# A second norm made by VectorE alone, and sums copied one unit earlier

## What was changed

VectorE subtracts the mean and multiplies by the scale in one operation, then multiplies by the root and adds the bias in a second. GpSimd's two operations for scale and bias go; it only adds the residual. In this attention ScalarE copies a unit's sums in the last slot of the next unit rather than in the first slot of the unit after that, and the ReLU moves from slot 6 to slot 7.

```diff
                     for u in range(ntu):
-                        if u == 0 and behind(at, 2) is not None:
+                        if dot and u == 0 and behind(at, 2) is not None:
                             flip(behind(at, 2))
+                        if not dot and u == ntu - 1 and behind(at, 1) is not None:
+                            flip(behind(at, 1))
                         if exists(at):
                             copy(at, u)
...
                 if (lag, s) == (4, 0):
+                    dve.wait_ge(DL.sem, DL.at(jj, "aggr2"))
+                    v.scalar_tensor_tensor(t[:, :], t[:, :], n2.mv[:, 0:1], rows["g2"][:, :], ALU.subtract, ALU.mult).then_inc(DL.sem, 1)
+                    dve.wait_ge(DL.sem, DL.at(jj, "gain2"))
                     dve.wait_ge(PL.sem, PL.at(jj, "rstd2"))
-                    v.tensor_scalar(z[:, :], t[:, :], n2.mv[:, 0:1], n2.rs[:, 0:1], ALU.subtract, ALU.mult).then_inc(DL.sem, 1)
+                    v.scalar_tensor_tensor(z[:, :], t[:, :], n2.rs[:, 0:1], rows["be2"][:, :], ALU.mult, ALU.add).then_inc(DL.sem, 1)
...
                 if what == "outer":
                     pool.wait_ge(DL.sem, DL.at(jj, "norm2"))
-                    pool.tensor_tensor(z[:, :], z[:, :], rows["g2"][:, :], ALU.mult).then_inc(PL.sem, 1)
-                    pool.wait_ge(PL.sem, PL.at(jj, "g2"))
-                    pool.tensor_tensor(z[:, :], z[:, :], rows["be2"][:, :], ALU.add).then_inc(PL.sem, 1)
-                    pool.wait_ge(PL.sem, PL.at(jj, "be2"))
                     wait_alone(pool, s_late[tp], (th + 1) * 16)
                     pool.tensor_tensor(z[:, :], z[:, :], x_late[tp][:, :], ALU.add).then_inc(PL.sem, 1)
...
-                if (lag, s) == (4, 6):
+                if (lag, s) == (4, 7):
                     act.wait_ge(DL.sem, DL.at(jj, "norm3"))
                     nc.scalar.activation(r2[tp][:, 0:D], x2[tp][:, :], ACT.Relu).then_inc(AR.sem, 1)
```

More of the change, by code:

```diff
@@ L1505, in make @@
         DV = Steps(sem("dve_post"), ["lo", "hi", "stats1", "aggr1", "g1", "be1"])
-        DL = Steps(sem("dve_late"), ["res2", "stats2", "aggr2", "norm2", "stats3", "aggr3", "norm3"])
+        DL = Steps(sem("dve_late"), ["res2", "stats2", "aggr2", "gain2", "norm2", "stats3", "aggr3", "norm3"])
         AC = Steps(sem("act_post"), ["yT"])
@@ L1512, in make @@
         PO = Steps(sem("pool_post"), ["eps1", "rstd1"])
-        PL = Steps(sem("pool_late"), ["eps2", "rstd2", "g2", "be2", "outer", "eps3", "rstd3"])
+        PL = Steps(sem("pool_late"), ["eps2", "rstd2", "outer", "eps3", "rstd3"])
         n_w = 11
```

## The program it belongs to

```python
y = _gat(x, edge_index, W, a_src, a_dst, gat_b)
y = _layernorm(y + x, ln1_g, ln1_b)
f = gelu(y @ W1 + b1) @ W2 + b2
return _layernorm(f + y, ln2_g, ln2_b)     # the second norm, with scale and bias
...
x = _layernorm(x + layer(x), axis=-1)      # the outer residual and the third norm
```

## The kernel as it stood

| what | value |
|---|---|
| median of 3 runs | 3894.78 us (3892.41 to 3898.09) |
| the profiled execution | 3897.6 us, its span 3895.8 us |
| TensorE, VectorE, ScalarE, GpSimd busy in the span | 95%, 59%, 52%, 14% |
| one tile of the second pass, by the start of VectorE's masked sum (L1141), 2419.09 to 2439.07 us | 19.98 us |
| mean of VectorE's norm with mean and root (L1602) | 413 ns |
| mean of GpSimd's scaling (L1620), bias (L1622) and residual (L1625) | 734, 3065 and 833 ns |
| ScalarE's copy of sums (L1037), ReLU (L1673) | 280 and 409 ns |

### Its profile

One profiled execution on the slowest core, in us unless ns is written; L12 is line 12 of the kernel. 1 busy time (PEld: TensorE's weight loads), 2 busy tenths in 40 slices (PEclk: granted clock), 3 DMA queues, 4 the chain that ended last, 5 costly groups with the idle time before them and its releaser, 6 DMA issues. The chain is left out here.

```text
span 3895.8 us, 69915 instructions
## 1 busy us (share of the span) xinstructions
PE 3707.3 (95%) x27529; PEld 2887.6 (74%) x27530; DVE 2282.9 (59%) x4502; ACT 2042.1 (52%) x3736; POOL 535.1 (14%) x599
## 2 busy tenths in 40 slices
PE   6999979999999999599999999889999999999999
PEld 3666647677777667487777777678888888888887
DVE  8999936556555655499999999500012221004665
ACT  3555546676666666499998999500001110003554
POOL 1000001111111111100005666500000000000000
PEclk9999979999999999799999999899999999999999
DMA  2555562332332332633343333153433333333332
GB/s 95 230 222 218 233 237 99 96 110 90 114 111 90 114 99 83 158 132 113 119 173 103 113 113 113 52 217 129 145 130 137 139 138 136 126 128 143 138 137 72
DMA packets 177364, 520.60 MB, mean 134 GB/s; under 512 B 54321, under 2 KB 141878, under 8 KB 143926
## 3 DMA queue, kind: packets, MB, share of 16 engines
q1 hardware_dynamic: 174534, 509.49, 37.6%
q10 hardware_dynamic: 2544, 7.08, 0.6%
HBM read 354.22 MB, written 162.29 MB: 133 GB/s over the span
## 5 line engine op out<-in xcount | busy, mean ns | idle before, releaser
L1850 PE MATMUL t_acc<-t_r,t_ct 128*128 128x256 f32 (+1 forms) x3750 | 857.9, 381 | 20.7 <-DMA t_r<-d_r 15.9
L1030 ACT ACTIVATE a_sm<-a_p_t 128x1024 f32<-128x1024 f32 (+1 forms) x800 | 667.3, 834 | 388.8 <-PE a_p_t L968 383.5
L1850 PEld LDWEIGHTS t_acc<-t_r,t_ct 128*128 128x128 f32 x3750 | 702.1, 191 | 115.8 <-DMA t_r<-d_r 16.9
L968 PE MATMUL a_p_t<-ident,a_sm 128*128 128x128 f32 x5000 | 701.0, 280 | 37.5 <-ACT a_sm L1024 25.4
L982 PE MATMUL a_p_o<-a_sm,a_v 128*64 128x128 f32 x10000 | 700.0, 279 | 28.2 <-ACT a_sumT L1037 27.4
L1024 ACT ACTIVATE a_sm<-a_sm,a_negm 128x1024 f32<-128x1024 f32 (+2 forms) x600 | 702.1, 1170 | 40.4 <-DVE a_negm L1090 40.1
L968 PEld LDWEIGHTS a_p_t<-ident,a_sm 128*128 128x128 f32 x5000 | 562.0, 143 | 213.2 <-issue 201.8
L982 PEld LDWEIGHTS a_p_o<-a_sm,a_v 128*64 128x64 f32 x10000 | 555.5, 137 | 206.5 <-issue 106.0
L1110 DVE CUSTOM_DVE_ANT_0 a_sm<-a_p_s,sh_rows 128x400 f32<-128x400 f32 x800 | 427.4, 571 | 424.5 <-PE a_p_s L954 408.1
L954 PE MATMUL a_p_s<-sh_a_bc,a_q 64*128 64x400 f32 x1600 | 397.1, 556 | 27.4 <-DMA sh_rows<-d_logs 21.7
L1131 DVE SCALAR_TENSOR_TENSOR a_sm<-sh_a_bc,sh_al 128x3125 f32<-128x3125 f32 x100 | 346.3, 3463 | 25.2 <-PEq L52 20.6
(11 more groups left out here) (248 smaller groups left out, 3690.8 us busy)
## 6 DMA issues: line engine op xcount, KB each, us to landing
t_ct<-d_ct SPq DMA_DIRECT2D x74, 1600.0 KB, 6.7
sh_rows<-d_full SPq DMA_DIRECT2D x50, 1600.0 KB, 7.1
d_logs<-logs SPq DMA_DIRECT2D x25, 1664.0 KB, 7.0
sh_rows<-d_logs SPq DMA_DIRECT2D x25, 1664.0 KB
d_ct<-ct SPq DMA_DIRECT2D x25, 1600.0 KB, 5.3
d_full<-sh_rows SPq DMA_DIRECT2D x25, 1600.0 KB, 5.9
t_ct<-d_full SPq DMA_DIRECT2D x25, 1600.0 KB, 6.9
t_x<-d_x SPq DMA_DIRECT2D x75, 128.0 KB, 6.6
```

Source lines behind the costliest of these rows:

```text
L968: m = nc.tensor.transpose(p_t[u % 2][:, i * P:(i + 1) * P], sm[buf][:, a * P:(a + 1) * P], ident[:, :])
L1030: nc.scalar.activation(sm[buf][:, a_row[u] * P:a_row[u + 1] * P], p_t[u % 2][:, 0:turns[u] * P], ACT.Copy).then_inc(s_copy, 1)
L1850: m = self.nc.tensor.matmul(self.acc[t % 2][:, 0:width], self.ct[t % 3][:, a * P:(a + 1) * P], rows[:, a, 0:width], start=a == 0, stop=a = ...
```

## Timing with the edit

The kernel needs nearly the same time, 0.17% less.

The changed kernel takes 3887.9 us (median of 16 runs, 3883.1 to 3894.8); the kernel before, run beside it, takes 3894.5 us (16 runs, 3889.2 to 3903.0). The ratio is 0.9983, with a 95% interval of 0.9975 to 0.9990: 6.6 us faster, between 3.9 and 9.7 us.

The account below looks back on a forecast made before the run. Two loops at nearly one rate, TensorE with ScalarE and VectorE, bound the second attention's second pass; VectorE binds afterwards. Tiles 3.5, lead about 1 and drain 1.5 us make 6 us off 3894.8: 3889 us, range 3881 to 3896.

Parts of the forecast that it names:

- The earlier copy takes about 0.6 us from the loop of TensorE and ScalarE: Second pass: ScalarE copies sums before the last weights, the division and the moved ReLU, shortening its loop by about 0.6 us.
- VectorE's loop falls by 0.17 us a tile, 3.5 us in all: Second pass, 21 tiles: 0.33 us back from the residual addition, against a norm ending 0.1 to 0.15 us later.
- The first residual addition: VectorE, second pass: without GpSimd's bias addition running into it, it falls from 0.61 us towards its twin's 0.28, giving 0.33.
- VectorE's wait for that root: Second norm, second pass: the first new operation fits into the 0.77 us wait, which shrinks to about 0.3.
- GpSimd's residual meets the masked sum as the scaling did: Second pass: GpSimd's residual addition still meets VectorE's large masked sum, at the same cost as the scaling.
- The feared way to the other side: GpSimd's small addition kept out another 0.48 us; VectorE's loop grows 0.25 us a tile, kernel 3899 us; slower: 0.08.
- The drain gives 1.5 us: Drain: VectorE's 7.9 us of waits for GpSimd shrink, mostly hidden behind the down projection; 1.5 us counted, the last tile's.
- a lead of 1 us once: Second pass: once VectorE binds, TensorE's loop eats a lead of about 1 us, once.
- Nothing ahead of the steady tiles: Stretch before the second pass's steady tiles: the forecast names no gain there; its 6 us has no term for it.

## Review

### Why the prediction was right

**The main cause.** Two loops ran side by side at one rate, 19.98 us a tile: VectorE's own, and that of TensorE and ScalarE waiting for each other. Each part of the change shortens one of them. With the norm moved alone, VectorE went at 19.83 us for a while and was then held at 19.99 us by its buffers, while ScalarE's copies of sums kept to 19.98 us; with the copy moved alone those copies came every 19.30 us for three tiles, until VectorE held them at 19.98 us and ScalarE waited 0.5 us a tile for it; with both the tile is 19.84 us. From the first second norm to the last score operation that took 386.3 us down to 383.3. The rest of the gain is what TensorE and ScalarE caught up once, 1.9 us, and a shorter chain of the last tile, 1.2 us. The kernel went from 3894.5 to 3887.9 us; 3889 us had been forecast, with a range of 3881 to 3896.

**The earlier copy takes about 0.6 us from the loop of TensorE and ScalarE, but VectorE then binds.** Right. That loop fell from 19.98 to 19.30 us, by 0.68 us, as long as it had not caught up with VectorE. TensorE's wait for copied sums fell from 0.86 to 0.19 us a tile, of which the tile got 0.14; the rest came back as other waits, of ScalarE for VectorE (5.4 us in 300 us, none before) and of TensorE for ScalarE's copied weights (from 4.2 to 9.1 us). Cutting GpSimd's residual addition to one column, which shortens VectorE's masked sum by 0.35 us, shortened the tile by 0.36 us.

**VectorE's loop falls by 0.17 us a tile, 3.5 us in all.** The mechanism was right, the size a little off: 0.14 us and 3.0 us. The first residual addition gave back 0.32 us as forecast (0.61 to 0.29 us). The norm, however, ended 1.40 us after the score operation instead of 1.17, 0.23 later and not 0.10 to 0.15, partly because GpSimd's root took 0.66 us instead of 0.57 while VectorE's new operation ran. So VectorE's wait for that root stayed at 0.53 us and did not shrink from 0.77 to the 0.3 us forecast.

**GpSimd's residual meets the masked sum as the scaling did.** Right: the masked sum took 3.77 us before and after, and 3.42 us once that addition had one column. The Trainium skill, "SBUF — State Buffer", section "Who interferes with whom", says that an operation of VectorE with two inputs in SBUF and a GpSimd operation that reads SBUF exclude each other, and that the one that comes second waits until the first is done. The trace agrees: GpSimd's small addition, 0.22 us when alone, took 3.36 us behind the score operation of 3.46 us, and the bias addition 3.78 us behind the masked sum.

**The feared way to the other side, GpSimd kept out for another 0.48 us.** It did not come: the small addition ended 0.07 us after the score operation before and after the change, although VectorE's next operation followed at once.

**The drain gives 1.5 us, and a lead of 1 us once.** The lead was the term most mis-sized. The prediction meant by it how far TensorE and ScalarE trail VectorE before they are held by it. They caught up for four tiles, three at 19.30 us and one at 19.52 against VectorE's 19.84, which makes 1.9 us. The last tile's own chain, from its down projection's sum to its ReLU, fell from 7.0 us (2522.0 to 2529.0 us) to 5.8 (2514.1 to 2519.9), so 1.2 us. Both show up in the drain, which fell from 72.8 to 64.3 us. Of these 8.5 us an estimated 5.5 were TensorE at the half clock in the profile of the kernel before; the 3.0 us left stand against 1.9 and 1.2 measured, and 2.5 forecast.

**Nothing ahead of the steady tiles.** Right for the change, as far as the runs show. That stretch fell from 446.0 to 444.5 us, but the difference is one wait of VectorE, 1.62 us, for a buffer that TensorE frees at the start of the attention, and the wait was over before the first copy of sums. Without it the stretch is 444.1 to 444.5 us in all the kernels. The wait was 0.86 to 2.33 us in the three profiles with the copy at its old place and 0 to 0.15 us in the four with the earlier copy; whether that is chance is open.

By single profiles the stretch from the first score operation to the next stage fell by 13.0 us (905.1 to 892.1). Without the clock's 5.5 and the early wait's 1.6 us it fell by 5.9 us, inside the interval of 3.9 to 9.7 us that the medians give, and close to the 6 us forecast. That closeness is partly luck: the tiles gave 0.5 us less and the last chain 0.3 us less than forecast, the lead 0.9 us more. How often the clock falls in the drain of the unprofiled runs is not known, nor how long the early wait is there.

### What to carry to other kernels

Where two loops run at one rate and neither shows a wait for the other, price both: a part that shortens only one of them is worth nothing in the steady state, and its gain appears only when the other is shortened as well. In the steady tiles such a change is worth the smaller of the two gains, here 0.14 us of VectorE's and not the 0.67 us of TensorE's. The fill and drain have to be added up by themselves, since parts that are worthless in the steady tiles can gain there: moving the copy alone left the tile at 19.98 us and still took about 2 us off the whole attention, moving the norm alone about 1.2 us, and both together 5.9 us (single profiles, with the clock's share and the early wait taken out). And before a shorter stretch is put down to a change, it is worth looking whether the time was gained ahead of the first instruction that the change touches: here 1.6 of the 13.0 us between two profiles were.

### What the runs showed of the hardware that was not expected

- TensorE's granted clock fell to 0.50, the level of 1.2 GHz, among the last matmuls of the drain in both profiles without any part of the change (from about 2500.5 to 2514 us in the kernel before, from 2550 to 2556.5 us in the same kernel with range tests), and in none of five profiles with at least one part, where the same groups of matmuls ran at full clock. Ahead of it TensorE had stood 1.67 and 1.66 us for ScalarE's GELU; but with the norm moved alone it stood 1.67 us at the same place and the clock held. The cause stays open.
- At the start of the second attention the granted clock went back from 0.50 to 1.00 at different times in the same matmuls: over seven profiles between about 19 and 24.5 us behind the start of the first masked sum, latest where TensorE's first matmul with the values had waited longest for their load (1.30 us).
- Testing the loaded counts against their range cost 47 us in the first stage, 1.9 us for each of its 25 tiles (12 values loaded on VectorE and 4 on TensorE each), and about 42 us of the whole (3937.1 against 3894.6 us).
- Two operations of VectorE with two SBUF inputs, one right behind the other, did not shut GpSimd out between them: its waiting addition was done 0.07 us after the first had ended.
